# Causal attention of the first stage: a ones column in V, and a slot pipeline across the batches

### Which function is being tuned?

```python
h = layernorm(x) * (1 + scale) + shift            # per batch b
q, k, v = (einsum("btm,mhd->bhtd", h, w) for w in (wq, wk, wv))
q, k = rope(rmsnorm(q)), rope(rmsnorm(k))         # the kernel rotates first; the mean square is the same
s = where(causal, einsum("bhid,bhjd->bhij", q, k) / 128, -inf)
o = einsum("bhij,bhjd->bhid", softmax(s), v)
x = x + gate * einsum("bhtd,hdm->btm", o, wo)
```

### What was edited?

The exponentials P become the stationary operand of the values product, and V the moving one, with a column of ones behind each head: the three products give the output by token with its denominator in column 128. VectorE takes the reciprocal of that column (128x2), multiplies by token, two transposes on TensorE turn the result back, and ScalarE copies it out of PSUM. The product with the ones matrix goes, and ScalarE's logarithm and exponential of the denominator with it.

The 11 slots of each batch become 8 slots of one pipeline that runs on: in slot s of pass `it` an engine works on head (s - lag) mod 8, of batch `it` or, where s < lag, of batch `it` - 1. The norm and the V products of a batch, and WO of the batch before, stand in fixed slots among the heads. A first pass without an older batch and a last pass without a new one are written out around the loop of seven. The modulation h moves from VectorE to ScalarE, and many drains with a separate semaphore signal become a signal on the instruction itself.

In order below: the tiles and the bank plan, TensorE, ScalarE, GpSimd, VectorE. The functions that are left out (norm, projections, rotation, scores) have the operations of before.

```diff
-        ones = sb("ones0", [128, 128])
-        V = sb("V0", [128, NT, H0 * D])
+        V = sb("V0", [128, NT, H0, D + 1])
+        rsum, Ot = sb("rsum0", [128, 2, NT]), sb("Ot0", [128, 2, NT, D])
...
+        LAG = {"qk": 2, "ss": 3, "S": 5, "O": 6, "OT": 7}
+        def at_slot(s, lag):
+            return (s - lag) % H0, s < lag
+        plan = []
+        for s in range(H0):
+            head = lambda k: f"{k}{at_slot(s, LAG[k])[0]}"
+            plan += [("V2", 7, 1)] if s == 3 else [("WO", 7, 1)] if s == 7 else []
+            plan.append((head("O"), 5, 1))
+            plan += [("V0", 7, 1)] if s == 2 else []
+            plan.append((head("S"), 3 + (s - LAG["S"]) % 2, 1))
+            plan += [("var", 7, 1)] if s == 1 else []
+            plan.append((head("OT"), 6, 1))
+            plan += {0: [("mean", 7, 1)], 4: [("V1", 7, 1)], 7: [("V3", 7, 1)]}.get(s, [])
+            plan += [(head("qk"), s % 2, 1), (head("ss"), 2, 1)]
+        jobs = Jobs(core.banks, plan, NB + 1)
...
+        def every_iteration(eng, body):
+            body(0, True, False)
+            with eng.Fori(1, NB) as it:
+                body(it, True, True)
+            body(NB, False, True)
...
+                def skip(name, it):
+                    pe.drain()
+                    pe.wait_ge(*jobs.free(it, name))
+                    pe.sem_inc(jobs.sem_filled(name), 1)
+                    pe.sem_inc(jobs.sem_drained(name), 1)
...
+                def values(it, b, i):
+                    n = f"O{i}"
+                    if i % 4 == 0:
+                        for t in range(NT):
+                            pe.wait_ge(*jobs.taken(b, f"V{2 * t + i // 4}"))
+                    pe.wait_ge(P_masked.sem, P_masked.at(b, i + 1))
+                    pe.wait_ge(*jobs.free(it, n))
+                    o, w = jobs.out(n), P[:, i % 2, :]
+                    nc.tensor.matmul(o[:, 0:D + 1], w[:, 0:128], V[:, 0, i, :], start=True, stop=True)
+                    nc.tensor.matmul(o[:, D + 1:2 * D + 2], w[:, 128:T], V[:, 0, i, :], start=True, stop=False)
+                    nc.tensor.matmul(o[:, D + 1:2 * D + 2], w[:, T:384], V[:, 1, i, :],
+                                     start=False, stop=True).then_inc(jobs.sem_filled(n), 1)
+                def turn_outputs(it, b, i):
+                    n = f"OT{i}"
+                    pe.wait_ge(*jobs.taken(made("O", b, i), f"O{i}"))
+                    pe.wait_ge(*jobs.free(it, n))
                     for t in range(NT):
+                        last = nc.tensor.transpose(jobs.out(n)[:, t * 128:(t + 1) * 128], Ot[:, i % 2, t, :], core.ident[:, :])
+                    last.then_inc(jobs.sem_filled(n), 1)
...
+                def body(it, front, mid):
+                    def head(op, k, s):
+                        i, older = at_slot(s, LAG[k])
+                        if mid if older else front:
+                            op(it, it - 1 if older else it, i)
+                        else:
+                            skip(f"{k}{i}", it)
+                    def do(part, name, op, *args):
+                        if part:
+                            op(it, *args)
+                        else:
+                            skip(name, it)
+                    for s in range(H0):
+                        if s == 3:
+                            do(front, "V2", project_values, 2)
+                        if s == 7:
+                            do(mid, "WO", outputs, it - 1)
+                        head(values, "O", s)
+                        if s == 2:
+                            do(front, "V0", project_values, 0)
+                        head(scores, "S", s)
+                        if s == 1:
+                            do(front, "var", variance)
+                        head(turn_outputs, "OT", s)
+                        if s == 0:
+                            do(front, "mean", mean)
+                        if s == 4:
+                            do(front, "V1", project_values, 1)
+                        if s == 7:
+                            do(front, "V3", project_values, 3)
+                        head(project, "qk", s)
+                        head(mean_square, "ss", s)
+                every_iteration(pe, body)
...
+                def modulate(it):
+                    if not_first(it):
+                        act.wait_ge(*jobs.filled(made("qk", it - 1, H0 - 1), f"qk{H0 - 1}"))
+                    act.wait_ge(hm_ready.sem, hm_ready.at(it, 1))
+                    nc.scalar.activation(h[:, :], cent[:, :], ACT.Identity, scale=core.mod[0][:, 1, bass.ds(it, 1)],
+                                         bias=core.mod[0][:, 0, bass.ds(it, 1)]).then_inc(h_ready.sem, 1)
...
+                def exps(b, i):
+                    before = two_before(b, i)
+                    if before:
+                        act.wait_ge(*jobs.filled(made("O", *before), f"O{before[1]}"))
+                    act.wait_ge(*jobs.filled(made("S", b, i), f"S{i}"))
+                    nc.scalar.activation(P[:, i % 2, :], jobs.out(f"S{i}")[:, 0:384], ACT.Exp, scale=1.0 / D)\
+                        .then_inc(jobs.sem_drained(f"S{i}"), 1)
...
+                def body(it, front, mid):
+                    def head(op, s, lag):
+                        i, older = at_slot(s, lag)
+                        if mid if older else front:
+                            op(it - 1 if older else it, i)
+                    for s in range(H0):
+                        head(squares, s, 2)
+                        if s == 0 and front:
+                            square_centered(it)
+                        head(roots, s, 3)
+                        if s == 2 and front:
+                            take_values(it, 2)
+                        head(exps, s, 4)
+                        if s == 0 and front:
+                            root_variance(it)
+                        if s in (1, 4, 6) and front:
+                            take_values(it, {1: 0, 4: 1, 6: 3}[s])
+                        head(take_outputs, s, 6)
+                        if s == 0 and front:
+                            modulate(it)
+                every_iteration(act, body)
...
+                nc.gpsimd.memset(V[:, :, :, D:D + 1], 1.0)
...
+                def body(it, front, mid):
+                    for s in range(H0):
+                        if front:
+                            rotary_sum(it, s)
+                        if s == 0 and mid:
+                            mask(it - 1, H0 - 1)
+                        if s > 0 and front:
+                            mask(it, s - 1)
+                every_iteration(pool, body)
...
+                def by_norm(b, i):
+                    before = two_before(b, i)
+                    if before:
+                        dve.wait_ge(*jobs.filled(made("S", *before), f"S{before[1]}"))
+                    dve.wait_ge(c_ready.sem, c_ready.at(b, i + 1))
+                    dve.wait_ge(rq_ready.sem, rq_ready.at(b, i + 1))
+                    nc.vector.tensor_tensor(qk[:, i % 2, :], c[:, i % 2, :], rq[:, i % 2, :], ALU.mult).then_inc(qkn_ready.sem, 1)
+                def by_sum(b, i):
+                    before = two_before(b, i)
+                    if before:
+                        dve.wait_ge(*jobs.filled(made("OT", *before), f"OT{before[1]}"))
+                    dve.wait_ge(*jobs.filled(made("O", b, i), f"O{i}"))
+                    o = jobs.out(f"O{i}")[:, 0:2 * D + 2].rearrange("p (t e) -> p t e", t=NT)
+                    nc.vector.reciprocal(rsum[:, i % 2, :], o[:, :, D])
+                    dve.drain()
+                    nc.vector.tensor_tensor(Ot[:, i % 2, :, :], o[:, :, 0:D], spread(rsum[:, i % 2, :], D, 2), ALU.mult)\
+                        .then_inc(jobs.sem_drained(f"O{i}"), 1)
...
+                def body(it, front, mid):
+                    def head(op, s, lag):
+                        i, older = at_slot(s, lag)
+                        if mid if older else front:
+                            op(it - 1 if older else it, i)
+                    for s in range(H0):
+                        if s == 2 and front:
+                            by_root(it)
+                        head(by_norm, s, 5)
+                        head(rotary, s, 3)
+                        if s == 7 and mid:
+                            add_out(it, it - 1)
+                        head(by_sum, s, 6)
+                        if s == 0 and front:
+                            center(it)
+                every_iteration(dve, body)
```

More of the change, by code:

```diff
@@ L285, in attention0 @@
[L285 to L296, removed]
@@ L297, in attention0 @@
-        plan.append(("WO", 7, 1))
-        jobs = Jobs(core.banks, plan, NB)
-        norm = Norm(core, jobs, "", cent, lsq, lrs, centered, squared, scaled)
-        x = core.xT
+        squared, scaled, hm_ready, h_ready = S("squared", 1), S("scaled", 1), S("hm", 1), S("h_ready", 1)
+        sq_ready, c_ready, rq_ready, qkn_ready, P_masked = (
```

(164 more changed lines are left out.)

50 lines of the change are left out of this document (3 added, 47 removed).

### What did one profiled run look like?

One profiled execution on the slowest core, in us unless ns is written; L12 is line 12 of the kernel. 1 busy time (PEld: TensorE's weight loads), 2 busy tenths in 40 slices (PEclk: granted clock), 3 DMA queues, 4 the chain that ended last, 5 costly groups with the idle time before them and its releaser, 6 DMA issues. The chain is left out here.

```text
span 3217.2 us, 95086 instructions
## 1 busy us (share of the span) xinstructions
PE 2583.6 (80%) x35976; PEld 1776.6 (55%) x35976; DVE 2141.5 (67%) x3172; ACT 1841.5 (57%) x3679; POOL 1400.7 (44%) x1045
## 2 busy tenths in 40 slices
PE   5777775555663737776599999999999999999995
PEld 4555553344552523332267676776777677676764
DVE  4465566710014038887588888888888888888884
ACT  3454453122331336664377777777777777777773
POOL 2233230444321224444355555555555555555550
PEclk9899898777876869998699999999999999999998
DMA  9200000135620310000111111111111121111110
GB/s 279 56 0 0 0 0 2 58 98 167 176 64 28 103 44 1 0 0 14 45 25 34 42 48 23 49 41 24 34 49 41 23 54 36 29 48 36 34 23 26
DMA packets 114372, 148.98 MB, mean 46 GB/s; under 512 B 10848, under 2 KB 98336, under 8 KB 109600
## 3 DMA queue, kind: packets, MB, share of 16 engines
q1 hardware_dynamic: 106112, 128.74, 15.2%
q0 software_dynamic: 8192, 19.35, 2.0%
HBM read 75.11 MB, written 28.90 MB: 32 GB/s over the span
## 5 line engine op out<-in xcount | busy, mean ns | idle before, releaser
L2166 POOL TENSOR_TENSOR c<-a,bq 128x1024 f32<-128x1024 f32 x192 | 454.0, 2365 | 375.5 <-DVE bq L2222 375.5
L2176 POOL TENSOR_TENSOR qn<-c,ss 128x1024 f32<-128x1024 f32 x192 | 374.8, 1952 | 28.3 <-issue 0.5
L1816 PE MATMUL ps<-wqk,xs 128*128 128x512 f32 x768 | 370.9, 606 | 12.1 <-POOL xs L2159 8.7
L2221 DVE TENSOR_TENSOR a<-ps,tab 128x512 f32<-128x512 f32 x384 | 262.8, 684 | 22.9 <-ACT sq L2001 12.5
L2001 ACT ACTIVATE sq<-ps 128x512 f32<-128x512 f32 x384 | 223.5, 594 | 91.0 <-PE ps L1816 90.9
L2222 DVE TENSOR_TENSOR bq<-ps,tab 128x512 f32<-128x512 f32 x384 | 261.6, 681 | 0.0
L2229 DVE TENSOR_REDUCE ss<-sq 128x16 f32<-128x1024 f32 x192 | 232.4, 1211 | 14.5 <-issue 14.5
L1222 POOL TENSOR_TENSOR hC<-hs,Cs 128x1024 f32<-128x1024 f32 x64 | 154.6, 2416 | 200.2 <-ACT Cs L1373 101.9
L1816 PEld LDWEIGHTS ps<-wqk,xs 128*128 128x128 f32 x768 | 135.6, 192 | 149.7 <-issue 137.9
L1827 PEld LDWEIGHTS ps<-ident,qn 128*128 128x128 f32 x1536 | 172.5, 141 | 78.0 <-issue 64.8
L433 POOL TENSOR_TENSOR cq<-a,bq 128x512 f32<-128x512 f32 x64 | 81.2, 1268 | 297.6 <-DVEq L469 297.6
(11 more groups left out here) (318 smaller groups left out, 6506.6 us busy)
## 6 DMA issues: line engine op xcount, KB each, us to landing
Ve<-Vo SPq DMA_DIRECT2D x96, 256.0 KB, 4.3
Ve<-Vo SPq DMA_DIRECT2D x96, 192.0 KB, 4.4
win_rows<-rows_q SPq DMA_DIRECT2D x24, 272.0 KB
outs_q<-win_out SPq DMA_DIRECT2D x24, 256.0 KB, 2.3
wqk<-in_wqkv SPq DMA_DIRECT2D x6, 1024.0 KB, 5.1
leaves<-in_q_w SPq DMA_DIRECT2D x1, 4096.0 KB, 15.8
leaves<-in_k_w SPq DMA_DIRECT2D x1, 4096.0 KB, 21.3
leaves<-in_v_w SPq DMA_DIRECT2D x1, 4096.0 KB
```

The source lines that it names most:

```text
L1816: nc.tensor.matmul(jobs.out(n), xs[:, t * 128:(t + 1) * 128], wqk[:, (2 * y + s) * 512:(2 * y + s + 1) * 512], start=True, stop=True).then ...
L2166: nc.gpsimd.tensor_tensor(f(c), f(a), f(bq), ALU.add).then_inc(c_ready.sem, 1)
L2176: nc.gpsimd.tensor_tensor(qn[:, t, y, :, :, :].rearrange("p h s e -> p h (s e)"), c[:, y, :, :, :].rearrange("p h s e -> p h (s e)"), spre ...
L2221: nc.vector.tensor_tensor(a[:, y, :, s, :], Zs, spread(table(0, s), H1), ALU.mult)
```

### How long did it take before?

| | |
|---|---|
| time, median of 3 runs | 3221.47 us (3220.03 to 3221.49) |
| time of the profiled execution | 3219.0 us |
| its span in the profile | 3217.2 us |
| TensorE busy (matmul) | 2583.6 us, 80% |
| VectorE busy | 2141.5 us, 67% |
| ScalarE busy | 1841.5 us, 57% |
| GpSimd busy | 1400.7 us, 44% |
| first stage: its last add into x starts | 491.9 us after the start of the span |

### What did the forecast say?

TensorE and VectorE, near 36 us a batch, with waits perhaps 39, bound the first stage: seven passes 273 us, first about 40, last about 25, 338 against 462 us. That is 124 us less: 3096 us, 3068 to 3135 (8 chances in 10).

### Faster or slower?

The kernel now needs 4.2% less time.

The kernel takes 3087.46 us (median of 8 runs, 3084.01 to 3091.79) against 3221.76 us for the kernel before in the same comparison: a ratio of 0.9581, 95% interval 0.9571 to 0.9592, 134.3 us less. The profiled execution took 3077.0 us.

A forecast was written before the change was run, and what follows sets the result against it.

The forecast's parts named there:

- The mechanism it named: First stage alone: the pipeline runs on from batch to batch, and the busiest engine then sets a batch; 124 us less.
- 21 of the 57.8 us of a batch: First stage, each batch: front (norm, V) and the three slots of filling and draining, 21 us, go.
- The cheaper values product: TensorE, each head: three new products take 0.67 us, half of the 1.34 us of the six old ones.
- Two engines near 36 us: First stage, each batch: TensorE needs 36 us and VectorE 35.5 us; ScalarE has room.
- the transposes: TensorE, each head: the two new transposes take at most 0.44 us together.
- The waits: First stage: engines waiting for each other, above all where V and WO crowd one slot, make a batch perhaps 39 us.
- six passes: First stage, loop: part of the seven full passes, put at 273 us together, perhaps 39 us a batch.
- the last: End of the first stage: the emptying last pass takes about 25 us.
- The first part: Start of the first stage: the first pass takes about 40 us, ahead of seven full passes of 273 us.
- The way to be slower: First stage: in-order queues wait in every slot, TensorE and VectorE parts add to 8.9 us, 641 us for 72 slots; chance 0.04.

### Why was the prediction right?

The prediction, 3096 us (3068 to 3135) for 3221 us, held: 3087.5 us were measured. The mechanism it named held too; the sizes of its terms were off in both directions.

- **The main cause.** It said that 21 of the 57.8 us of a batch, the norm, V, the filling and the emptying of the head pipeline, go because the pipeline runs on across the batches. That is the main cause: with everything else of the change kept and only the overlap of the batches undone, a batch took 52.5 us instead of 37.0 us, the stage ended at 448.2 us instead of 355.6 us, and the kernel took 3163.6 us instead of 3087.5 us. By the ends of the stage the overlap carries 92.6 of the 136.8 us by which the change shortened it.
- **Not all of the 21 us needed the overlap.** Without it the stage still ended 44 us earlier than before (448.2 for 492.4 us): V stands among the heads instead of ahead of them, so that the first rotation comes 5.8 us after the norm instead of 9.1, and a slot takes 4.14 us instead of 4.60. The prediction did not part these from the overlap. Drains and separate signals put back into the new kernel cost 13.6 us of its time (9.1 us of the stage), but in the overlapped loop, where VectorE's norm product became shorter with them (1.09 us on average instead of 1.35). In a slot where it did not, they cost 0.46 us, as much as the slots had become shorter. How the 44 us divide between the order inside a batch and the signals is not shown: no run changed either alone in a loop without overlap, and the move of h to ScalarE was not tried by itself.
- **The cheaper values product.** The prediction counted it as room on TensorE, 3.5 us a head instead of 3.8. Alone, in the old loop, it was worth nothing: a batch took 58.0 us, where it had taken 57.8, as VectorE's slot grew to 4.92 us from 4.61 and TensorE only waited longer for it. In the overlapped loop it is worth 30 us: with the old product put back a batch took 41.2 us instead of 37.0 us and the kernel 3117.1 us (the stage ended 35 us later). The part pays only once the overlap has made TensorE the limit.
- **What bounds a batch.** Two engines near 36 us was right in kind. TensorE's work is 34.1 us: 8 heads of 3.29 us, four V products of 0.86 us, WO 3.46 us (206.87 to 210.33 us in the timeline) and two small products of 0.43 us. The term that was too large is the transposes, "at most 0.44 us" a head, which took 0.22 us. VectorE's work is 8 x 4.0 us and 2.1 us of small operations, 34 us instead of 35.5 us, as its norm product took 1.35 us instead of 1.56. TensorE is the floor: with one of VectorE's three rotary products left out a batch fell only from 37.0 to 35.2 us, though VectorE's busy time in it fell by 9.2 us, and TensorE was then busy 34.2 of 35 us.
- **The waits.** They were put at 3 us, 36 to 39 us a batch. Measured are 37.0 us on 34.1 us of work, so the waits were sized about right, though nothing had been worked out for them, and the 2 us of error lie in the work. They were expected above all in the slot that V and WO share. VectorE does stand there, 0.42 us for WO and, right behind that slot, 1.82 us for GpSimd's rotary sum; TensorE does not, but stands 0.5 us for VectorE's norm product in two other slots of a batch and 0.69 us for h before the first V product. By the adds, the way from the stage's first product to the first add took 69.8 us (29.8 to 99.6 us) for 79 us in the forecast, six passes 222 us for 234 us, and the last 33.4 us (321.7 to 355.1 us) for 25 us: 325 us for 338 us. The first part was put 9 us too long and the last 8 us too short; that these cancel is luck.
- **The way to be slower**, in-order queues that wait on each other in every slot, did not come: TensorE's longest wait in a batch is the 0.69 us for h, and no slot comes near the 8.9 us that would have given 3400 us: eight of them, with V and WO, take 37.0 us.

### What carries over to other kernels?

A loop whose body fills and empties a pipeline of its own pays for both in every turn. Compare the distance of two turns with the steady distance inside a turn times the count: here 57.8 us against 8 x 4.61 us, and the difference, 21 us, is about what running on across the turns can bring (with the overlap alone undone, 15.5 us of it were lost again). Judge a cheaper operation by the engine that limits after the change, not by the one that limits before: the same product was worth nothing in one loop and 30 us in the other.

### What did the hardware show?

**VectorE stands while GpSimd adds.** The norm product reads two SBUF tensors. Alone it takes 0.68 us; over the stage, mostly beside GpSimd's rotary sum, it averages 1.35 us. Two stretches of the timeline of the kernel after, the first with no GpSimd work beside it:

```profile
185.78 0.68 DVE L608 TENSOR_TENSOR qkn<-cq,rq 128x512 f32<-128x512 f32 x1
...
194.02 1.27 POOL L558 TENSOR_TENSOR cq<-a,bq 128x512 f32<-128x512 f32 x1
194.32 1.52 DVE L608 TENSOR_TENSOR qkn<-cq,rq 128x512 f32<-128x512 f32 x1
```

GpSimd ends at 195.29 us and VectorE at 195.84 us, 0.55 us later, which is most of its own 0.68 us: little of its work was done before GpSimd had ended. A rotation product, which reads PSUM, took 0.68 us beside GpSimd's mask (from 183.37 us, the mask from 183.63 us) as without. The Trainium skill, "SBUF — State Buffer", section "SBUF: two separate sides", calls the shared port pair of the two engines an exclusive lock, held for a whole instruction, which a VectorE operation with two SBUF inputs meets when GpSimd reads SBUF; the trace agrees, with the 0.55 us behind GpSimd's end.

**The full clock came with the overlap.** The busy times of the kernel before in the norm of a batch and in its V products (columns: stretch, its length, busy us of TensorE, its weight loads, VectorE, ScalarE and GpSimd, each with the count, granted clock, DMA share, GB/s), and behind them the new kernel with its overlap undone, in the norm and the first products of a batch:

```profile
203.00:208.00 5.00, 1.26 (x3) 0.80 (x4) 1.26 (x3) 1.31 (x3) 0.00 (x0) 0.80 0.00 0
208.00:214.00 6.00, 6.00 (x10) 2.47 (x9) 0.00 (x0) 1.97 (x4) 0.00 (x0) 0.60 0.00 0
...
190.00:200.00 10.00, 6.72 (x13) 3.93 (x14) 2.20 (x5) 3.70 (x7) 0.00 (x0) 0.66 0.00 0
```

TensorE was busy for 1.26 of 5 us while the norm ran, and the V products behind it were granted 0.60 of full speed, mostly the lower of its two levels, 1.2 of 2.4 GHz. Four of them took 6.2 us (207.43 to 213.63 us), where four at the pace of the kernel after, 0.86 us each, take 3.4 us. After the change TensorE has no such pause, and the granted clock is 1.00 over a batch (180 to 217 us); with the overlap undone the pause and the lower clock are back, 0.66 from 190 to 200 us. So in the V products alone some 2.8 us of the 20.8 us by which a batch was longer were clock, part of the same cause. The Trainium skill, "TensorE: Matmul & The Clock Gate", section "What's actually happening", says that "the default state is throttled, and activity releases the throttle"; the trace agrees, with 0.60 behind the pause and 1.00 without one.

**A drain with a signal of its own costs VectorE 0.2 us each**, as two gaps of 0.21 and 0.22 us put down to issue show in a slot of the new kernel with its drains put back: the slot, with two of them, takes 4.60 us for 4.14.
